# Gate matmul in the step size's bank, evicted with the next chunk's convolution; weight casts regrouped

### Which function is being tuned?

```python
D, ED, N, K, R = 1024, 2048, 16, 15, 64
def mamba(x):                                  # x: 2048 tokens x 1024
    xn = layernorm(x) * gamma + beta
    xin, z = split(xn @ W_in.T + b_in)         # 2 x 2048 channels
    xc = silu(causal_conv(xin, taps=15) + conv_b)
    dt, B, C = split(xc @ W_x.T)               # 64, 16, 16
    delta = softplus(dt @ W_dt.T + b_dt)
    h[t] = h[t-1] * exp(delta * A) + delta * B * xc      # 2048 x 16 states
    y = (sum_n h * C + xc * D_param) * silu(z)           # silu(z) is the gate
    return x + y @ W_out.T + b_out
x = x + mamba(layernorm(x))
x = x + ffn(layernorm(x))                      # 1024 -> 4096 -> 1024, gelu, rank-16 term
x = x + block_attention(layernorm(x))          # 16 heads, blocks of 64
x = x + ffn(layernorm(x))
```

### What was edited?

The gate matmul z writes to psF2, the bank of dt, instead of psF1, the bank of the convolution. For units 0 to 13 of each chunk but the last, it runs with the front end of the next chunk, and one step evicts the convolution of unit c of chunk p+1 and the gate of unit c of chunk p, both by Silu; units 14 and 15, and the last chunk, keep a step of their own. The next chunk's front end is spread over the whole scan. The second x tile goes to a buffer of its own (a third of xq) and is asked for at the start, ahead of the casts. The projection's weights are cast in 16 single tiles with at most two under way, instead of 6 groups; the later casts are set to spread over more of the scan, and each weight load waits for its own group of four tiles instead of the whole weight.

```diff
-CAST_I = (0, 1, 2, 4, 8, 12, 16)
+PAIRED = 14
 def front(p, t0, dt):
-            due = t0 + dt * 0.1 * j
+            due = t0 + dt * 0.03 * j
...
-                add("PE", 15 * tile_us(t), due, "conv", k, after=[...], bank=1)
-                add("ACT", 0.6, due, "silu", k, after=[("conv", k), ("wo", p - 2, 1, 7)], table="S", bank=-1)
+                add("PE", 15 * tile_us(t), due, "conv", k, after=[...])
+                g = k - 16
+                if g >= 0 and g % 16 < PAIRED:
+                    add("PE", 8 * tile_us(TOK[p - 1]), due, "z", g, after=[("z", g - 1), ("z_load", g), ("conv", k), ("ln0_ev", TL[p - 1] + NT[p - 1] - 1), ("gate_b", g - 2)], bank=1)
+                    add("ACT", 1.1, due, "silu_z", k, after=[("z", g), ("wo", p - 2, 1, 7), ("silu", k - 1), ("z_ev", g - 1)], table="S", bank=-1)
...
 def load(w, d):
-            add("SP", 0.05, d - 12, "pw_load", w, after=[tiles.get(w - NPW), ("cast", kind, N_CAST[kind] - 1)], lands=3.5)
+            add("SP", 0.05, d - 12, "pw_load", w, after=[tiles.get(w - NPW), ("cast", kind, (i - {"o": 0, "1": 16, "2": 48, "q": 80, "v": 96}[kind]) // 4)], lands=3.5)
...
     add("SP", 0.05, -400, "x_load", 0, lands=5.0)
+    add("SP", 0.05, -400, "x_load", 1, lands=5.0)
-    for i in range(6):
-        add("POOL", 0.6, -390 + i, "cast", "i", i, after=[("init",), ("x_load", 0)], lands=3.0 + 5.0 * CAST_I[i + 1])
+    for i in range(16):
+        add("POOL", 0.6, -390 + i, "cast", "i", i, after=[("init",), ("x_load", 1), ("xi_load", i - 4)], lands=5.0)
...
-            add("POOL", 0.6, span[0] * n / 32, "cast", kind, i, after=[("carry_st", n)], lands=10.0)
+            add("POOL", 0.6, span[0] * n / 24, "cast", kind, i, after=[("carry_st", 4 * n // 3)], lands=10.0)
-    front(1, span[0] * 0.15, span[0] * 0.75)
+    front(1, 0.0, span[0] * 0.93)
-            front(p + 1, base[p] + span[p] * 0.12, span[p] * 0.76)
+            front(p + 1, base[p] - span[p] * 0.04, span[p] * 0.97)
...
 # pool_program, cast "i"
-                    e.dma_start(out=s_Wi[c0:c1, :, :], in_=h_Wi[c0:c1, :, :]).then_inc(cs_i[i], 16)
+                    if i >= 2:
+                        e.wait_ge(cs_i[(i - 2) % 3], 16 * ((i - 2) // 3 + 1))
+                    e.dma_start(out=s_Wi[i, :, :], in_=h_Wi[i, :, :]).then_inc(cs_i[i % 3], 16)
 # tensor_program, "conv"
-                if zs >= 1:
-                    e.wait_ge(z_ev, zs)
 # tensor_program, "dt"
+                if zs >= 1:
+                    e.wait_ge(z_ev, zs)
+                dts += 1
 # tensor_program, "z"
-                e.wait_ge(cv_ev, convs)
+                if dts >= 1:
+                    e.wait_ge(sp_act, dts)
-                    mm = e.matmul(out=psF1[:, 0:t], lhsT=wz[...], rhs=xn_m[...], ...)
+                    mm = e.matmul(out=psF2[:, 0:t], lhsT=wz[...], rhs=xn_m[...], ...)
 # scalar_program
+        def gate(g):
+            t, c = TOK[g // 16], g % 16
+            e.wait_ge(z_mm, g + 1)
+            if g >= 2:
+                e.wait_ge(yf_mul, g - 1)
+            e.activation(out=sz[:, g % 2, 0:t], in_=psF2[:, 0:t], func=AF.Silu, bias=col(V_BIN, 16 + c)).then_inc(z_ev, 1)
...
                 e.activation(out=xcy[:, p % 2, c, 0:t], in_=psF1[:, 0:t], func=AF.Silu, bias=col(V_CB, c)).then_inc(cv_ev, 1)
+                if name == "silu_z":
+                    gate(k - 16)
```

More of the change, by code:

```diff
@@ L66, in add @@
         key = (name,) + a
-        needs = [at[b] for b in after if b in at]
-        if name in last:
+        needs = list(after)
+        if name in last and name not in ("z", "z_ev", "silu"):
             needs.append(last[name])
-        last[name] = at[key] = len(made)
-        made.append((eng, us, due, key, sorted(set(needs)), table, lands, bank))
+        last[name] = key
+        at[key] = len(made)
+        made.append((eng, us, due, key, needs, table, lands, bank))
     base, span = [0.0], []
@@ L85, in front @@
             i = TL[p] + j
-            due = t0 + dt * 0.1 * j
-            if i:
+            due = t0 + dt * 0.03 * j
+            if i >= 2:
                 add("SP", 0.05, due - 10, "x_load", i, after=[("ln0_tr", i - 1)], lands=4.0)
@@ L94, in front @@
             k = 16 * p + c
-            due = t0 + dt * (0.1 * n + (1 - 0.1 * n) * c / 17)
+            due = t0 + dt * (0.03 * n + (1 - 0.03 * n) * c / 17)
             if c < 16:
-                add("SP", 0.05, due - 20, "xi_load", k, after=[("xi", k - 2), ("xdbl", p - 1), ("cast", "i", max(i for i in range(6) if CAST_I[i] <= k % 16))], lands=3.5)
+                add("SP", 0.05, due - 20, "xi_load", k, after=[("xi", k - 2), ("xdbl", p - 1), ("cast", "i", k % 16)], lands=3.5)
                 add("POOL", 0.4, due - 10, "head", k, after=[("init",), ("conv", k - 2), ("xi_ev", k - 16)])
@@ L109, in front @@
                     add("SP", 0.05, due - 20, "diag_load", k, after=[("conv", k - 2), ("diag_st", k - 16)], lands=5.0)
-                add("PE", 15 * tile_us(t), due, "conv", k, after=[("xi_ev", k), ("head", k), ("diag_mk", k), ("diag_load", k), ("silu", k - 1)], bank=1)
-                add("ACT", 0.6, due, "silu", k, after=[("conv", k), ("wo", p - 2, 1, 7)], table="S", bank=-1)
+                add("PE", 15 * tile_us(t), due, "conv", k, after=[("xi_ev", k), ("head", k), ("diag_mk", k), ("diag_load", k), ("silu", k - 1)])
+                g = k - 16
+                if g >= 0 and g % 16 < PAIRED:
+                    add("PE", 8 * tile_us(TOK[p - 1]), due, "z", g, after=[("z", g - 1), ("z_load", g), ("conv", k), ("ln0_ev", TL[p - 1] + NT[p - 1] - 1), ("gate_b", g - 2)], bank=1)
+                    add("ACT", 1.1, due, "silu_z", k, after=[("z", g), ("wo", p - 2, 1, 7), ("silu", k - 1), ("z_ev", g - 1)], table="S", bank=-1)
+                    at[("silu", k)] = at[("z_ev", g)] = at[("silu_z", k)]
+                else:
+                    add("ACT", 0.6, due, "silu", k, after=[("conv", k), ("wo", p - 2, 1, 7), ("silu", k - 1)], table="S")
         due = t0 + dt
@@ L124, in scan @@
             if b == 0:
-                add("PE", 0.35, due - 2.2 * hs, "dt", g, after=[("dbl_ev", p), ("sp", g - 1), ("cast", "d", 0), ("zero",)])
-                add("ACT", 2.4 * t / 384 + 0.3, due - 2.0 * hs, "sp", g, after=[("dt", g), ("delta", g - 1), ("dxb", g - 2), ("exps", 4 * g - 5)], table="E")
+                add("PE", 0.35, due - 2.2 * hs, "dt", g, after=[("dbl_ev", p), ("sp", g - 1), ("cast", "d", 0), ("zero",), ("z_ev", g - 3)], bank=1)
+                add("ACT", 2.4 * t / 384 + 0.3, due - 2.0 * hs, "sp", g, after=[("dt", g), ("delta", g - 1), ("dxb", g - 2), ("exps", 4 * g - 5)], table="E", bank=-1)
                 add("DVE", t * 0.0013 + 0.08, due - 1.3 * hs, "delta", g, after=[("sp", g)])
@@ L142, in scan @@
             if b == 1:
-                add("PE", 8 * tile_us(t), due + 0.5 * hs, "z", g, after=[("z_load", g), ("ln0_ev", TL[p] + NT[p] - 1), ("gate_b", g - 2)], bank=1)
-                add("ACT", 0.6, due + hs, "z_ev", g, after=[("z", g), ("gate_b", g - 2)], table="S", bank=-1)
+                if p + 1 == NCH or g % 16 >= PAIRED:
+                    add("PE", 8 * tile_us(t), due + 0.5 * hs, "z", g, after=[("z", g - 1), ("z_load", g), ("ln0_ev", TL[p] + NT[p] - 1), ("gate_b", g - 2)], bank=1)
+                    add("ACT", 0.6, due + hs, "z_ev", g, after=[("z", g), ("z_ev", g - 1), ("gate_b", g - 2)], table="S", bank=-1)
                 add("DVE", t * 0.0014 + 0.08, due + 2.2 * hs, "gate_a", g, after=[("y", h)])
@@ L169, in norm @@
                 i = ln_ix(q, s, j)
-                add("DVE", 0.85, d, "ln_xn", q, s, j, i, after=[("ln_rstd", q, s), ("ln_tr", i - 2), ("lora_es", s // 2)])
+                add("DVE", 0.85, d, "ln_xn", q, s, j, i, after=[("ln_rstd", q, s), ("ln_tr", i - 2), ("lora_es", s // 2 if q == 0 and s != 2 and j == 2 else -1)])
                 at[("ln_xn", i)] = at[("ln_xn", q, s, j, i)]
@@ L266, in schedule @@
     add("SP", 0.05, -400, "x_load", 0, lands=5.0)
+    add("SP", 0.05, -400, "x_load", 1, lands=5.0)
     add("SP", 0.3, -399, "init", lands=5.0)
-    for i in range(6):
-        add("POOL", 0.6, -390 + i, "cast", "i", i, after=[("init",), ("x_load", 0)], lands=3.0 + 5.0 * CAST_I[i + 1])
-    add("POOL", 0.6, -350, "cast", "x", 0, lands=30.0)
-    add("POOL", 0.6, -349, "cast", "d", 0, lands=30.0)
-    add("POOL", 0.6, -348, "cast", "z", 0, lands=50.0)
+    for i in range(16):
+        add("POOL", 0.6, -390 + i, "cast", "i", i, after=[("init",), ("x_load", 1), ("xi_load", i - 4)], lands=5.0)
+    add("POOL", 0.6, -370, "cast", "x", 0, lands=10.0)
+    add("POOL", 0.6, -369, "cast", "d", 0, lands=12.0)
+    add("POOL", 0.6, -368, "cast", "z", 0, lands=20.0)
     front(0, -head, head)
@@ L293, in schedule @@
     for i, step in enumerate(made):
-        missing[i] = len(step[4])
-        for b in step[4]:
+        needs = set(at[b] for b in step[4] if b in at)
+        missing[i] = len(needs)
+        for b in needs:
             users[b].append(i)
@@ L389, in build_program @@
```

(73 more changed lines are left out.)

### What did one profiled run look like?

How to read it: one execution, slowest core, us unless ns; L and a number is a source line. 1 busy time by engine, 2 the same in 40 slices (tenths; PEclk the granted TensorE clock), 3 DMA queues, 4 the chain that set the end, 5 groups by cost and what they waited for, 6 DMA issues and landing times.

```text
span 3129.0 us, 46665 instructions; the slowest of 8 cores (3092.0 to 3129.0 us)
## 1 busy us (share of the span) xinstructions
PE 2351.9 (75%) x14080; PEld 1326.9 (42%) x14080; DVE 2244.7 (72%) x1791; ACT 2138.3 (68%) x3603; POOL 463.8 (15%) x524
## 2 busy tenths in 40 slices
PE   0623444579787789888799888889877889598969
PEld 0511222255463345444345444354544455353645
DVE  0656645899987889897888897788996787841020
ACT  1255756798996797996796997696986596640131
POOL 0111212113121101131121130031120021010000
PEclk9865777799988899999899999999999999697778
DMA  8479989446346345436545436545425545245636
GB/s 130 143 132 128 139 156 142 112 138 191 117 154 196 124 138 163 119 113 176 154 131 168 129 106 174 159 131 157 145 83 144 168 119 156 57 126 177 197 109 203
DMA packets 226089, 446.19 MB, mean 143 GB/s; under 512 B 26780, under 2 KB 51676, under 8 KB 224728
## 3 DMA queue, kind: packets, MB, share of 16 engines
q1 hardware_dynamic: 224056, 406.90, 44.5%
q0 software_dynamic: 1792, 36.31, 9.7%
HBM read 462.93 MB, written 52.43 MB: 165 GB/s over the span
## 4 chain that ended last, share of the span: by engine, by line
PE 40%; DVE 15%; DMA 13%; ACT 12%; issue 11%; SPq 3%; DVEq 3%; another core or an unknown queue 2%; ACTq 1%; POOL 1%; POOLq 0%
PE psPP L840 12%; PE psPP L812 7%; DVE hall L1169 5%; DMA wxi<-s_Wi 4%; PE psF L714 4%; ACT dA L1000 3%; PE psPP L861 3%; PE psY L762 3%; PE psPP L780 3%; SPq L576 2%; DVE hall L1179 2%; DMA diag<-s_diag 2%; DVE hall L1158 2%; ACT L1000 2%
## 5 line engine op out<-in xcount | busy, mean ns | idle before, releaser
L1169 DVE TENSOR_TENSOR_SCAN hall<-dA,hall 128x1544 bf16<-128x1544 f32 (+1 forms) x384 | 1150.0, 3010 | 73.4 <-ACT dA L1000 66.9
L1000 ACT ACTIVATE dA<-delta,vec_sb 128x384 f32<-128x384 f32 (+1 forms) x1536 | 755.8, 568 | 69.2 <-DVE hall L1169 36.9
L812 PE MATMUL psPP<-xnT,pw 128*128 128x384 bf16 (+1 forms) x3072 | 527.4, 319 | 42.7 <-ACT hT L1060 38.1
L840 PE MATMUL psPP<-pw,hT 128*128 128x512 bf16 x2048 | 486.0, 398 | 37.7 <-DMA pw<-s_W 30.0
L812 PEld LDWEIGHTS psPP<-xnT,pw 128*128 128x128 bf16 x3072 | 306.5, 101 | 210.6 <-issue 65.7
L1158 DVE TENSOR_TENSOR hall<-dxb,bcB 128x3072 bf16<-128x3072 bf16 (+1 forms) x192 | 301.0, 1569 | 73.2 <-PE psY L762 58.6
L762 PE MATMUL psY<-hall,eye 128*128 128x384 bf16 (+1 forms) x1536 | 281.3, 330 | 80.1 <-DVE hall L1179 75.3
L1179 DVE TENSOR_TENSOR hall<-hall,bcC 128x3072 bf16<-128x3072 bf16 (+1 forms) x192 | 302.2, 1574 | 51.1 <-POOL carry L669 29.3
L663 POOL COPY hall<-carry 128x8 bf16<-128x8 bf16 x192 | 184.9, 964 | 1025.0 <-PE psY L762 1022.2
L840 PEld LDWEIGHTS psPP<-pw,hT 128*128 128x128 bf16 x2048 | 205.3, 101 | 302.5 <-issue 126.1
L714 PE MATMUL psF<-xinp,diag 128*128 128x384 bf16 (+1 forms) x1440 | 262.5, 341 | 87.8 <-DMA diag<-s_diag 46.6
(11 more groups left out here) (124 smaller groups left out, 2635.2 us busy)
## 6 DMA issues: line engine op xcount, KB each, us to landing
pw<-s_W SPq DMA_DIRECT2D x768, 256.0 KB, 3.0
diag<-s_diag SPq DMA_DIRECT2D x80, 480.0 KB, 3.5
wxi<-s_Wi SPq DMA_DIRECT2D x96, 256.0 KB, 3.0
wz<-s_Wz SPq DMA_DIRECT2D x96, 256.0 KB, 2.9
pw<-s_Wo SPq DMA_DIRECT2D x96, 256.0 KB, 3.5
pw<-s_Wqk SPq DMA_DIRECT2D x96, 256.0 KB, 3.1
pw<-s_Wv SPq DMA_DIRECT2D x48, 256.0 KB, 3.1
xt<-x SPq DMA_DIRECT2D x16, 512.0 KB, 4.4
```

Of the source, the lines that this page charges most:

```text
L812: mm = e.matmul(out=psP[c % 4][:, 0:t], lhsT=pw[:, w % NPW, k * 128:(k + 1) * 128], rhs=xnT[:, k, 0:t], start=(k == 0), stop=False)
L840: mm = e.matmul(out=psP[(1 + at) % 4][:, :], lhsT=hT[:, 2 * kp + kk, j * 128:(j + 1) * 128], rhs=pw[:, w % NPW, kk * 512:(kk + 1) * 512], ...
L1000: o = e.activation(out=seg[:, n, 2:2 + t], in_=delta[:, g % 2, 0:t], func=AF.Exp, scale=col(V_A, 16 * (g % 16) + 4 * (grp % 4) + n))
L1169: e.tensor_tensor_scan(out=seg, data0=dA[:, grp % 3, 0:4 * (t + 2)], data1=seg, initial=0.0, op0=ALU.mult, op1=ALU.add).then_inc(sc_dve, 1)
```

### How long did it take before?

| what | value |
| --- | --- |
| time, median of 3 runs | 3111.81 us |
| profiled execution: its time, span of its slowest core | 3130.91 us, 3129.0 us |
| busy PE, DVE, ACT, POOL | 75%, 72%, 68%, 15% |
| DVE busy in 0-469, 469-2660, 2660-3129 us | 244.7, 1858.0, 142.0 us |
| PE busy in the same stretches | 170.7, 1804.2, 377.0 us |
| ACT busy in the same stretches | 216.7, 1780.1, 141.7 us |
| DMA engines' busy share in 0-78, 235-313, 313-391 us | 0.85, 0.90, 0.93 |

### What was predicted before the run?

The prediction took VectorE's scan to set the pace and summed 3111.8 - 40 - 25 - 30 = about 3015 us, between 2945 and 3090, with 0.70 for faster by over 2%.

### Faster or slower?

Change in run time: -1.2%.

The change takes 0.9881 of the time before (95% interval 0.9841 to 0.9921), that is about 37 us of 3111.8 us; its two undisturbed runs took 3073.63 and 3083.56 us, the latter being the profiled one (span 3082.0 us). The median of all five runs, 3264.77 us against 3203.38 us of before, holds runs in which the cores of a die were granted a lower clock, so the ratio leaves those out.

What follows compares the result with a forecast made beforehand.

Steps and rivals of the forecast that it cites:

- 40 us at the start: Start: second x tile loaded ahead of the casts lets the first projection begin near 25 us, not 79; 40 of 54 us kept.
- 25 us in the first scan: First scan: casts spread a third wider take away part of VectorE's waits for y; 25 us counted of 87.
- 30 us in the later scans: Later scans: paired gate evictions spare up to 140 table loads, 180 us of ScalarE time; 30 us counted.
- The way to the other side that was named: Five chunk boundaries: late last projection exposes about 20 us each of row loads and softplus; about 3115 us, not faster.

### Why was the prediction right in two terms and wrong in the third?

The forecast was 3015 us from three savings: 40 us at the start, where the second x tile no longer waits behind the weight casts, 25 us in the first scan from casts spread over more time, and 30 us in the later scans from fewer activation table loads on ScalarE. The ratio 0.9881 puts the change at about 3075 us: faster, but by 1.2% and not by the 3.1% forecast, so not by over 2%. That 3075 us lies in the stated range is not owed to the sum: one of its terms did not come, and a loss of about its size stands in none.

**The main cause.** The change gained at the start and in the first scan about what was forecast, and gave some 30 us of it back in the last scan, where the gate matmul now shares a PSUM bank (an accumulator of TensorE) with the step size. With the pairing taken out (gate matmul, its eviction and the next front end where they were), the kernel takes 0.9761 of before, 74 us less, against 40 + 25 = 65 us forecast for the other two terms. With the pairing kept and only the last chunk's gate put back into the convolution's bank, it takes 0.9775. These two cannot be told apart, and the change itself takes 0.9881: that one shared bank is worth some 33 of the 37 us that the pairing costs. In the traces the last scan is 382 us in the change and 352 us in both other kernels (medians of the eight cores).

**The step that failed: "I count 30 us" for the later scans.** The loads fell nearly as forecast, by 121 (491 to 370) where at most 140 were counted, and ScalarE's busy time by 161 us. But the four scans between the first and the last took 1872 us in sum in the change, 1875 us in the kernel without the pairing and 1867 us before (medians of the cores): 3 us came instead of 30. The row that should have decided is VectorE's wait for dA, the exponentials of ScalarE: 66.9 us before, 55.1 us after. Of 161 us less work on ScalarE, 12 us showed in the wait that ends at VectorE. Put into the kernel before by itself, the pairing made these four scans 15 us shorter and the last one 26 us longer, and the whole was slower, 1.0034. So a count of what ScalarE saves is no term of the sum. What the saved loads would be worth alone stays open: no run has them without the shared bank and the next front end stretched over the whole scan, and that stretch without them took 0.9921, so they may have paid for what it costs. The Trainium skill's page "ScalarE: Activation LUTs", section "What ACT_TABLE_LOAD costs", prices a switch at 2.66 us with a drain; by it the 121 loads would be worth about 320 us of ScalarE, an estimate, and this case shows 161 us.

**What the forecast overlooked.** It has no term for the move of the gate to the other bank. Before, a gate matmul and the next step size in TensorE's order could stand back to back, since they wrote to different banks. In one bank the kernel's semaphores let the step size follow only once the gate is evicted, so the planner of the step list put it later, behind W_out or W2 matmuls: by a median of 13 us instead of 3 us in the last scan, and by 22 to 24 us at the worst places looked at. VectorE ran out of units: it idled 103 us in the last scan instead of 78. In the last chunk nothing is paired and the convolution's bank lies unused, so this loss buys nothing. The loss stands in the plan itself: schedule(), which simulates the engines, gives the last scan 387 us in the change and 370 us before, without the pairing and with the bank freed. The page "PSUM — Partial Sum Buffer" of the Trainium skill, in its section "Summary: rules for kernel authors", has reads of one matmul's output kept to a different bank while another matmul runs, guarded by semaphores. The kernel keeps to that: in the trace 0.97 us lie between the starts of the two matmuls in different banks and 21.7 us in one; no run here breaks the rule.

**The way to the other side that was named** was that each boundary between chunks would expose some 20 us of row loads and softplus. Such waits came, 20.1 and 20.9 us at two boundaries, but they were not the cost: pairing all 16 units removed them and the time stayed (0.9883), and the kernel with the last bank freed kept them and was 33 us faster. What took their place when they were removed is not shown.

**The start, 40 us forecast, 30 us measured** (first dbx, the first step of the scan on VectorE, on one core from 192.9 to 162.5 us). The mechanism was right: the second x tile came at once, and TensorE's first projection began at 25.4 us instead of 79.6, as forecast. But the front end behind it, up to the first delta, took 114 us instead of 87. Casts became a limit as forecast, but a small one: TensorE waited 18.9 us there for cast weights, 14.3 before. More was added by the diagonal matrices that VectorE builds, 17.8 us instead of 4.1; VectorE, ahead of building them, stood 15.9 us for the third x tile, whose load is still behind the casts.

**The first scan, 25 us forecast, 25 us measured**, as far as medians of the cores can tell: the first scan became 49 us shorter and the second 24 us longer, which is the mechanism of the forecast, with some of the bytes moving into the second scan. With the later casts alone in their old rhythm the first scan was 46 us longer and the second 22 us shorter, and the kernel took 0.9953 instead of 0.9881.

**What stays open** is why the stretched front end alone (0.9921) costs as much as the whole pairing. Its last scan was also long (374 us), with no bank shared, but it holds 80 W2 matmuls more, some 18 us of TensorE.

### What carries over to other kernels?

Before counting what an engine is spared, look at how much of its work ends a wait of the engine that sets the pace: here 161 us less on ScalarE took 12 us off such waits. Moving a result to another accumulator bank ties two chains that were free of each other, and in a fixed step order the second goes behind whatever the planner had ready; keep the move to the stages that need it, and look separately at the last one, where here 30 us were lost for nothing. Where a planner makes the order, compare its stages before and after first: here it had the loss in its plan. A rival explanation that the trace shows plainly, like a 20 us wait, still has to be removed on the chip before it is called the cause.

### What did the runs show of the hardware that was not expected?

An activation table switch cost its 1283 ns and nothing beside it. Behind all table loads on this core the next activation began 11 to 12 ns after the load. In ScalarE's timeline of the change a load starts within 0.02 us of the end of the activation before it, and the next activation within 0.02 us of the load's end:

```profile
1321.22 2.14 ACT L1033 ACTIVATE dA<-delta,vec_sb 128x384 f32<-128x384 f32 x4
1323.37 1.28 ACT L1086 ACT_TABLE_LOAD   x1
1324.67 0.81 ACT L1086 ACTIVATE hT<-psPP 128x768 bf16<-128x768 f32 x1
```

The drain of about 1.4 us that the Trainium skill's page on ScalarE adds to each switch is not there; here the measurement decides.

The last scan repeats closely from core to core: it took 350.4 to 353.7 us on the eight cores before and 379.4 to 382.7 us on those of the change, which is why it could be read from single traces. That does not hold for every stage: while the casts run, the first scan of the change took 321.7 to 353.6 us, so there one core is no measure.
